# Two-layer graph network with a residual LayerNorm: one-input variance, the output's moments beside layer 2's, and layer 1's transposes inside the projections of layer 2

## The edit

`veps` was a `scalar_tensor_tensor` of two tensors in SBUF (`eps_units` and a column of `moments`). It becomes a `tensor_scalar` with one tensor input, in which the variance is the second operand as a per-partition scalar; for the output it is a plain addition of the epsilon. The output's group (`y`, `bn_stats`, `bn_aggr`, and now a `veps` and a `neg_mean` of its own) moves on VectorE from between layer 1's LayerNorm instructions to just ahead of layer 2's group, behind layer 2's mask. On GpSimd layer 1's deviation becomes one column wide and layer 2's two, and on ScalarE the output rows are written right behind layer 2's `normed`. On TensorE the three transposes of layer 1's `normed` move from ahead of layer 2's projections into them, behind the project step with index 6.

```diff
@@ -102,7 +102,7 @@
         proj_split = [sb(f"proj_split{k}", [P, 2, 2, D], F32R) for k in (1, 2)]
         gathered = [sb(f"gathered{k}", [P, D]) for k in (1, 2)]
         normed = [sb(f"normed{k}", [P, D]) for k in (1, 2)]
-        stats6 = [sb(f"stats6_{k}", [P, 2, 6]) for k in (1, 2)]
+        stats6 = sb("stats6", [P, 3, 6])
         rows = [sb(f"rows{k}", [P, 2, COLS]) for k in (1, 2)]
         scaled = sb("scaled", [P, D])
         shifted = sb("shifted", [P, D])
...
@@ -112,7 +112,7 @@
         moments = [sb(f"moments{k}", [P, 2, 2]) for k in (1, 2)]
         neg_mean = [sb(f"neg_mean{k}", [P, 2]) for k in (1, 2)]
-        eps_units = [sb(f"eps_units{k}", [P, 2, 2]) for k in (1, 2)]
+        eps_units = [sb(f"eps_units{k}", [P, 2]) for k in (1, 2)]
         veps = [sb(f"veps{k}", [P, 2]) for k in (1, 2)]
         rstd = [sb(f"rstd{k}", [P, 2]) for k in (1, 2)]
         nbias = [sb(f"nbias{k}", [P, 2]) for k in (1, 2)]
...
@@ -322,7 +321,8 @@
                 return nc.tensor.matmul(p_proj[:, which, 0:D], hT[k][:, slot, st, c, :],
                                         w[:, k, which, mv, c, :], start=(n == 0), stop=(n == 8))
-            def project_and_score(i, k, b, slot, other, b_other, slot_other, b_before, b_gather=None):
+            def project_and_score(i, k, b, slot, other, b_other, slot_other, b_before, b_gather=None,
+                                  b_normed=None):
...
@@ -345,6 +345,8 @@
                         step = score_step(other, slot_other, n // 2)
                         if n // 2 == C - 1:
                             step.then_inc(s_parts[other], 1)
+                    if b_normed is not None and live(i, b_normed) and n == 6:
+                        transpose_normed(b_normed)
                     if b_gather is not None and n == 16:
                         gather(k, b_gather)
...
@@ -380,6 +382,13 @@
                 last.then_inc(s_gather[k], 1)
+            def transpose_normed(b):
+                done(pe, s_normed[0], b)
+                for c in range(C):
+                    last = nc.tensor.transpose(p_gather[0][:, c * P:(c + 1) * P],
+                                               normed[0][:, c * P:(c + 1) * P], ident[:])
+                last.then_inc(s_normedT, 1)
             pe.wait_ge(s_setup, 5)
             pe.wait_ge(s_ident_r, 1)
             project_and_score(-1, 1, -3, 1, 0, 0, 0, -1)
...
@@ -392,14 +401,7 @@
                 project_and_score(i, 0, i, p, 1, i - 2, p, i - 3)
                 if live(i, i - 3):
                     gather(1, i - 3)
-                if live(i, i - 1):
-                    done(pe, s_normed[0], i - 1)
-                    for c in range(C):
-                        last = nc.tensor.transpose(p_gather[0][:, c * P:(c + 1) * P],
-                                                   normed[0][:, c * P:(c + 1) * P], ident[:])
-                    last.then_inc(s_normedT, 1)
-                project_and_score(i, 1, i - 2, p, 0, i + 1, q, i)
+                project_and_score(i, 1, i - 2, p, 0, i + 1, q, i, None, i - 1)
                 if live(i, i):
                     done(pe, s_lo[1], i - 1)
...
@@ -409,52 +411,63 @@
         @block.vector
         def _(dve):
-            def normalise_rows(k, b, slot, b_y, slot_y):
-                layer, final = b is not None, b_y is not None
-                if layer:
-                    done(dve, s_gather[k], b)
-                    done(dve, s_diag[k], b)
-                    if k == 1:
-                        done(dve, s_normed[k], b - 1)
-                    nc.vector.scalar_tensor_tensor(
-                        out=gathered[k][:], in0=proj[k][:, SELF, :], scalar=col(rows[k], slot, DIAG),
-                        in1=p_gather[k][:, 0:D], op0=ALU.mult, op1=ALU.add).then_inc(s_whole[k], 1)
-                if final:
-                    done(dve, s_shifted, b_y)
-                    moved(dve, s_xn, b_y, slot_y)
-                    done(dve, s_o, b_y - 1)
-                    nc.vector.scalar_tensor_tensor(out=y[:], in0=shifted[:], scalar=0.0,
-                                                   in1=xn[:, slot_y, :], op0=ALU.max,
-                                                   op1=ALU.add).then_inc(s_y, 1)
-                if layer:
-                    done(dve, s_whole[k], b)
-                    nc.vector.bn_stats(stats6[k][:, LAYER], gathered[k][:]).then_inc(s_stats[k], 1)
-                if final:
-                    done(dve, s_y, b_y)
-                    nc.vector.bn_stats(stats6[k][:, FINAL], y[:]).then_inc(s_y_stats, 1)
-                if layer:
-                    done_apart(dve, s_stats[k], b)
-                    nc.vector.bn_aggr(moments[k][:, LAYER], stats6[k][:, LAYER]).then_inc(s_moments[k], 1)
-                if final:
-                    done_apart(dve, s_y_stats, b_y)
-                    nc.vector.bn_aggr(moments[k][:, FINAL], stats6[k][:, FINAL]).then_inc(s_y_moments, 1)
-                which = slice(FINAL if not layer else LAYER, FINAL + 1 if final else LAYER + 1)
-                last = s_y_only if not layer else s_veps[k]
-                if layer:
-                    done(dve, s_moments[k], b)
-                    done(dve, s_denom2[k], b)
-                if final:
-                    done(dve, s_y_moments, b_y)
+            def row_moments(k, b, slot):
+                done(dve, s_gather[k], b)
+                done(dve, s_diag[k], b)
+                if k == 1:
+                    done(dve, s_normed[k], b - 1)
                 nc.vector.scalar_tensor_tensor(
-                    out=veps[k][:, which], in0=eps_units[k][:, slot, which], scalar=GNN_EPS,
-                    in1=moments[k][:, which, 1], op0=ALU.mult, op1=ALU.add)
-                nc.vector.tensor_scalar(neg_mean[k][:, which], moments[k][:, which, 0], -1.0, None,
-                                        ALU.mult).then_inc(last, 1)
+                    out=gathered[k][:], in0=proj[k][:, SELF, :], scalar=col(rows[k], slot, DIAG),
+                    in1=p_gather[k][:, 0:D], op0=ALU.mult, op1=ALU.add).then_inc(s_whole[k], 1)
+                done(dve, s_whole[k], b)
+                nc.vector.bn_stats(stats6[:, k], gathered[k][:]).then_inc(s_stats[k], 1)
+                done_apart(dve, s_stats[k], b)
+                nc.vector.bn_aggr(moments[k][:, LAYER], stats6[:, k]).then_inc(s_moments[k], 1)
+            def row_variance(k, b, slot, s_last):
+                done(dve, s_moments[k], b)
+                done(dve, s_denom2[k], b)
+                nc.vector.tensor_scalar(veps[k][:, LAYER:LAYER + 1], eps_units[k][:, slot:slot + 1], GNN_EPS,
+                                        moments[k][:, LAYER, 1:2], ALU.mult, ALU.add)
+                nc.vector.tensor_scalar(neg_mean[k][:, LAYER:LAYER + 1], moments[k][:, LAYER, 0:1], -1.0, None,
+                                        ALU.mult).then_inc(s_last, 1)
+            def output_moments(b, slot):
+                done(dve, s_shifted, b)
+                moved(dve, s_xn, b, slot)
+                done(dve, s_o, b - 1)
+                nc.vector.scalar_tensor_tensor(out=y[:], in0=shifted[:], scalar=0.0,
+                                               in1=xn[:, slot, :], op0=ALU.max,
+                                               op1=ALU.add).then_inc(s_y, 1)
+                done(dve, s_y, b)
+                nc.vector.bn_stats(stats6[:, 2], y[:]).then_inc(s_y_stats, 1)
+                done_apart(dve, s_y_stats, b)
+                nc.vector.bn_aggr(moments[1][:, FINAL], stats6[:, 2]).then_inc(s_y_moments, 1)
+            def output_variance(b):
+                done(dve, s_y_moments, b)
+                nc.vector.tensor_scalar(veps[1][:, FINAL:FINAL + 1], moments[1][:, FINAL, 1:2], OUT_EPS, None,
+                                        ALU.add)
+                nc.vector.tensor_scalar(neg_mean[1][:, FINAL:FINAL + 1], moments[1][:, FINAL, 0:1], -1.0, None,
+                                        ALU.mult).then_inc(s_y_veps, 1)
+            def normalise_layer1(i, q):
+                row_moments(0, i - 1, q)
+                row_variance(0, i - 1, q, s_veps[0])
+            def normalise_layer2(i, q):
+                row_moments(1, i - 3, q)
+                row_variance(1, i - 3, q, s_veps[1])
+            def normalise_output(i, p):
+                output_moments(i - 4, p)
+                output_variance(i - 4)
             def add_bias(k, b, sides_too):
...
@@ -521,10 +532,11 @@
             def iteration(i, p):
                 q = 1 - p
                 if after_last_graph(i):
-                    normalise_rows(1, i - 3, q, None, 0)
-                if live(i, i - 1) or live(i, i - 4):
-                    normalise_rows(0, i - 1 if live(i, i - 1) else None, q,
-                                   i - 4 if live(i, i - 4) else None, p)
+                    normalise_layer2(i, q)
+                if live(i, i - 1):
+                    normalise_layer1(i, q)
+                if live(i, i - 4) and not live(i, i - 2):
```

(69 more changed lines are left out.)

## What the kernel has to compute

```python
def layer(h, params):                      # twice, over x of shape (128 graphs, 128 nodes, 384)
    wl, b_l, ws, b_s, wr, b_r, g, beta = params
    u = jnp.einsum('bid,bjd->bij', h, h) / temper
    a = jax.nn.softmax(u, axis=-1)
    delta = a * adjacency_matrix
    attn = delta / (jnp.sum(delta, axis=-1, keepdims=True) + 1e-10)
    hl = h @ wl.T + b_l
    hs = h @ ws.T + b_s
    hr = h @ wr.T + b_r
    diag_a = jnp.diagonal(attn, axis1=1, axis2=2)
    ctx = einsum(attn * upper, hl) + diag_a[..., None] * hs + einsum(attn * lower, hr)
    mean = ctx.mean(-1, keepdims=True)
    var = ctx.var(-1, keepdims=True)
    o = (ctx - mean) / jnp.sqrt(var + 1e-12) * g + beta
    return (jax.nn.relu(o), None)
...
return _layernorm(x + layer2(layer1(x)))   # this one with eps 1e-5, no gain or shift
```

## Baseline

| what | value |
|---|---|
| median of 3 runs | 1752.2 us (1751.63 to 1754.78) |
| span of the profiled execution | 1751.1 us |
| TensorE matmul busy | 1700.1 us, 97% |
| VectorE busy | 1549.8 us, 89% |
| GpSimd busy | 1383.5 us, 79% |
| ScalarE busy | 960.6 us, 55% |
| chain that ended last | VectorE 38%, GpSimd 29%, issue 21%, ScalarE 9%, TensorE 2% |
| its longest lines | `veps` 13%, `rstd` 9%, `y` 7%, `shifted` 7%, `scaled` 7%, stats 7% |

### Its profile

How to read it: one execution, slowest core, us unless ns; L and a number is a source line. 1 busy time by engine, 2 the same in 40 slices (tenths; PEclk the granted TensorE clock), 3 DMA queues, 4 the chain that set the end, 5 groups by cost and what they waited for, 6 DMA issues and landing times.

```text
span 1751.1 us, 34427 instructions
## 1 busy us (share of the span) xinstructions
PE 1700.1 (97%) x10112; PEld 1649.2 (94%) x10112; DVE 1549.8 (89%) x4122; ACT 960.6 (55%) x2310; POOL 1383.5 (79%) x1930
## 2 busy tenths in 40 slices
PE   7999999999999999999999999999999999999995
PEld 7999999999999999999999999999999999999995
DVE  6888988888988898888889888989898989888996
ACT  5555555555555555555555555555555555555553
POOL 3787888887888778887888787888788887888885
PEclk9999999999999999999999999999999999999997
DMA  4121111111111111121112111211111111111111
GB/s 162 46 60 49 55 52 57 51 54 54 55 55 49 56 53 55 49 60 49 55 49 60 49 55 50 60 51 54 54 56 53 52 57 53 55 49 59 50 45 38
DMA packets 93904, 97.62 MB, mean 56 GB/s; under 512 B 10688, under 2 KB 92864, under 8 KB 93888
## 3 DMA queue, kind: packets, MB, share of 16 engines
q1 hardware_dynamic: 93888, 97.43, 18.2%
HBM read 72.22 MB, written 25.17 MB: 56 GB/s over the span
## 4 chain that ended last, share of the span: by engine, by line
DVE 38%; POOL 29%; issue 21%; ACT 9%; PE 2%; DVEq 1%; POOLq 1%; DMA 0%; ACTq 0%; SPq 0%
DVE veps L453 13%; POOL rstd L688 9%; DVE y L431 7%; POOL shifted L228 7%; POOL scaled L224 7%; DVE stats L436 7%; ACT normed L602 5%; ACT p_score L585 3%; DVE gathered L423 3%; POOL nbias L691 3%; DVE moments L442 2%; DVE neg_mean L456 2%; PE p_proj L322 2%; DVE moments L445 1%; POOL attnT_split L682 1%
## 5 line engine op out<-in xcount | busy, mean ns | idle before, releaser
L322 PE MATMUL p_proj<-w,hT_layer 128*128 128x384 f32 x6912 | 1409.2, 345 | 0.6 <-DVE w L500 0.6
L322 PEld LDWEIGHTS p_proj<-w,hT_layer 128*128 128x128 f32 x6912 | 1155.6, 189 | 9.3 <-DVE w L500 1.0
L602 ACT ACTIVATE normed<-gathered,nbias,rstd 128x384 f32<-128x384 f32 x256 | 181.4, 709 | 722.1 <-POOL nbias L691 722.1
L218 POOL TENSOR_TENSOR proj_split<-proj,proj_split 128x768 fp32r<-128x768 f32 x252 | 464.1, 1842 | 5.3 <-issue 5.3
L453 DVE SCALAR_TENSOR_TENSOR veps<-eps_units,moments 128x1 f32<-128x1 f32 (+1 forms) x259 | 330.6, 1276 | 21.4
L377 PE MATMUL p_gather<-proj_split,attnT_split 128*128 128x384 f32 x1536 | 310.9, 337 | 9.0 <-DVE proj_split L218 3.5
L682 POOL TENSOR_TENSOR attnT_split<-attnT,attnT_split 128x256 fp32r<-128x256 f32 x256 | 189.8, 741 | 126.5 <-DVE rows L485 123.1
L377 PEld LDWEIGHTS p_gather<-proj_split,attnT_split 128*128 128x128 f32 x1536 | 271.8, 189 | 9.6 <-issue 7.3
L466 DVE TENSOR_TENSOR proj<-p_proj,bias_all 128x768 f32<-128x768 f32 x256 | 241.5, 943 | 4.6 <-PE p_proj L322 4.6
L316 PE MATMUL p_score<-hT_layer 128*128 128x256 f32 x768 | 216.0, 283 | 5.0 <-POOL hT_layer L707 5.0
L596 ACT ACTIVATE proj_split<-proj 128x768 fp32r<-128x768 f32 x256 | 212.7, 831 | 0.0
(11 more groups left out here) (47 smaller groups left out, 1630.8 us busy)
## 6 DMA issues: line engine op xcount, KB each, us to landing
xt_raw<-xT SPq DMA_DIRECT2D x128, 192.0 KB, 2.4
xn<-x SPq DMA_DIRECT2D x128, 192.0 KB, 2.5
out<-o SPq DMA_DIRECT2D x128, 192.0 KB, 1.9
adj_layer<-adj SPq DMA_DIRECT2D x256, 64.0 KB, 1.9
w_raw<-WT SPq DMA_DIRECT2D x6, 576.0 KB, 7.5
bias_all<-bias SPq DMA_DIRECT2D x2, 576.0 KB, 9.1
gain<-gain_row SPq DMA_DIRECT2D x1, 192.0 KB, 9.5
shift<-shift_row SPq DMA_DIRECT2D x1, 192.0 KB, 10.6
```

What stands on the lines that cost most here:

```text
L218: op.tensor_tensor(proj_split[k][:, LO], proj[k][:, UP:LOW + 1, :], proj_split[k][:, HI].bitcast(F32), ALU.subtract).then_inc(s_proj_lo[k], 1)
L322: return nc.tensor.matmul(p_proj[:, which, 0:D], hT[k][:, slot, st, c, :], w[:, k, which, mv, c, :], start=(n == 0), stop=(n == 8))
L602: nc.scalar.activation(rows_out, rows_in, ACT.Identity, bias=nbias[k][:, which:which + 1], scale=rstd[k][:, which:which + 1]).then_inc(s_r ...
```

## Forecast, written ahead of the run

A 13.3 us ring through GpSimd, ScalarE and VectorE was taken as the bound; minus 0.3, nothing, and minus and plus 0.3 us gave about 13.0, net 0.25 times 125: 31 off 1752.2, or 1721 us, 8 in 10 between 1704 and 1737.

## On the chip

The edit saved 2.4% of the run time.

The changed kernel takes 1710.9 us (median; 1709.0 to 1711.6) beside 1752.9 us for the kernel before: a ratio of 0.9759, 95% interval 0.9746 to 0.9773, so 42 us or 2.4% faster. The forecast was 1721 us with a range of 1704 to 1737 us.

The account below looks back on a forecast made before the run.

Parts of the forecast that it names:

- a ring through GpSimd, ScalarE and VectorE: Closed loop from layer 1's low halves through layer 2's LayerNorm, exponential, mask and sides: 13.3 us an iteration, cut to about 13.0.
- That the transposes' place gives little: TensorE, layer 1 transposes: moving them alone would gain little, as the loop through GpSimd, ScalarE and VectorE must shrink too.
- TensorE's gap of 0.51 us: TensorE's weight loads for layer 1's transposes wait for `normed`: 38.1 us in 74 iterations; at most 64 us to gain.
- The handoffs, minus 0.3 us: From `veps` to `rstd` in both layers: 0.17 us each, both gone once one-input `veps` finishes before GpSimd's L218.
- still fits: VectorE's longer layer 2 group has room, as `veps` loses some 1.6 us a busy iteration that nobody else takes.
- `y` against GpSimd, plus and minus 0.3 us: GpSimd's L699 of layer 2's half gives back 0.3 us; `y` meeting layer 1's sides costs 0.3 us.
- The two-column `rstd` that moved from layer 1 to layer 2: The pair of deviations changes layer: 0.709 against 0.542 us, plus 0.17 and minus 0.17, nothing in sum.
- The net, 0.25 us an iteration: Whole kernel: saving left after all terms, times 125 iterations, 31 us off 1752.2 us.
- the cut below that by TensorE's own stream: TensorE's own work lies at about 13.0 us too; three transposes inside it cost an estimated 0.1 us more than in the gap.

## Afterwards

### Why the prediction was right, and what was mis-sized

**The cause.** The kernel before ran at the pace of a ring through GpSimd, ScalarE and VectorE, of which TensorE was only a follower. In it, GpSimd's `rstd` came 0.18 us (layer 1) and 0.16 us (layer 2) after the end of GpSimd's own low-half subtraction ahead of it (the handoff below), because VectorE's `veps`, with two SBUF inputs, couldn't finish while GpSimd ran that subtraction: layer 2's averaged 1732 ns for one element per partition, and 214 ns once it had one tensor input. The change brought these handoffs to -0.04 and 0.07 us, 0.31 us less in sum, and the iteration from 13.42 to 13.06 us; over 128 graphs that would be 46 us, and 42 us were measured (where the other 4 us lie is open). The one-input form alone, in the kernel before, gave 1721.1 us (ratio to the kernel before 0.9803). The whole change with the two-input form put back took 1733.7 us (0.9877) against 1710.9 us (0.9759): layer 2's handoff came back, but not layer 1's, as moving the output's group lets layer 1's `veps` start before the subtraction. The one-input form in layer 2 alone, in the kernel before, gave 1732.3 us (0.9864), with layer 2's handoff gone and layer 1's as it was.

**That the transposes' place gives little.** The prediction said that TensorE's gap of 0.51 us in front of the transposes only mirrored the ring, so that moving them alone would gain little. Right: moved alone they left the kernel at 1753.8 us (ratio 0.9991, 0.9982 to 1.0001), with 34.7 us of TensorE's 38.1 us of waits reappearing at the start of layer 2's projections; put back in the changed kernel they left it at 1711.8 us (0.9755) against 1710.9 us (0.9759).

**The handoffs, minus 0.3 us.** The prediction said that `rstd`'s waits for VectorE, 0.17 us each in the two layers, would both go. Right in sum, measured 0.31 us, but not evenly: layer 1's fell by 0.22 us and layer 2's by 0.09 us only. In the changed kernel `neg_mean` of layer 2 ends only 0.06 to 0.10 us before the subtraction, behind the output's five instructions, which now stand ahead of its group, and `rstd` follows it by about 0.15 us. So the statement that VectorE's longer group "still fits" was nearly but not wholly so; that this lateness is what keeps the 0.11 us is read from timelines and no run isolates it. With the two-input form put back, `neg_mean` ends 0.08 us after the subtraction and `rstd` again follows it by about 0.15 us, so the handoff follows `neg_mean`. In the kernel before `rstd` follows it by 0.08 us; there it waits for one signal of VectorE, and in the changed kernel layer 2's waits for two, the output's and its own. Whether the second wait makes the difference is open. With the one-input variance and a single-column `neg_mean` in the kernel before, where the output's group stays with layer 1, both handoffs are at -0.04 us and the kernel takes 1704.0 us.

**`y` against GpSimd, plus and minus 0.3 us.** The prediction said that moving `y` frees one GpSimd instruction and holds another. Right. GpSimd's denominator instruction behind layer 2's sides fell from 0.57 to 0.27 us on average, and the sides' subtraction of layer 1, which `y` now overlaps, rose from 0.74 to 1.00 us. The two-column `rstd` that moved from layer 1 to layer 2 cancelled as said: 709 and 542 ns before, 699 and 546 ns after.

**The net, 0.25 us an iteration: too small.** It was 0.36 us. The ring's terms themselves were nearly right: -0.31, -0.30 and +0.26 us make -0.35 us, where the prediction had -0.3 us. The step that failed is the cut below that by TensorE's own stream, which the prediction put at about 13.0 us and set against a pace of 13.3 us. 13.3 us is only an iteration away from the loop's boundary, and those fell to 12.93 us; the mean was 13.42 us and fell to 13.06 us. TensorE's iteration less its recorded waits was 12.90 us on average before and 12.94 us with the transposes moved alone, so inside the projections they cost it 0.04 us; the prediction had 0.1 us, for which it named no row. In the changed kernel it was at most 12.99 us. That left at least 0.43 us of room below 13.42 us, and the ring's whole gain came through: 42 us, where 125 times 0.25 us had given 31. That the ring still sets the pace with the transposes ahead of the projections is seen from two kernels in which TensorE runs in the same order: the changed one with the transposes put back took 1711.8 us (0.9755), and the kernel before with the one-input `veps` and a single-column `neg_mean`, whose handoffs are 0.10 us shorter in sum, 1704.0 us (0.9711). But TensorE is close behind: in the changed kernel it shows a wait in 21 of some 76 iterations, 4.9 us in 1000 us. The forecast of 1721 us was 10 us too slow, inside its range.

**What the prediction took for granted.** It looked only at the number of inputs. A one-input `neg_mean` of two columns is held all the same: it averaged 747 ns while GpSimd subtracted, against 144 ns for one column. In the changed kernel every such instruction has one column, and the question never arose. VectorE's `bn_stats`, with one input, took its usual 0.56 us in the middle of the subtraction. `gathered`, with one input in SBUF and one in PSUM, started 0.03 us ahead of it and took its usual 0.61 us beside it; none starts inside one between 400 and 1400 us. The Trainium skill, "SBUF — State Buffer", section "SBUF: two separate sides", describes a pair of ports that VectorE and GpSimd share as an exclusive lock: the instruction that starts first has it to its end, and it concerns VectorE instructions in a 2-port mode, or with two SBUF inputs against a GpSimd instruction that reads SBUF. The traces of the kernel before agree: the two-input `veps` ended 0.00 to 0.03 us after GpSimd's subtraction, `y` 0.40 to 0.42 us after the one that it met, and GpSimd's denominator instruction, held by `y`, took 0.57 us instead of 0.27 us. "VectorE: DVE Perf Modes" in the Trainium skill, section "Mode 2×_2P — use both read ports for one tensor", gives such a mode to a `tensor_scalar` in SBUF whose outermost dimension longer than one is even, or odd and equal in source and destination. Two columns are such a dimension, and one column has none. No row names the mode of an instruction, so that this is the reason is not shown; the hold of two columns and not of one agrees with it.

**What the change could have left out.** The one-input `veps` and a single-column `neg_mean` in the kernel before took 1704.0 us (ratio 0.9711, 0.9695 to 0.9727), against 0.9759 (0.9746 to 0.9773) for the whole change. Of the three parts of the change, the one-input variance alone, in the kernel before, gave 34 us. The other two with the two-input form in both layers gave 22 us, as moving the output's group frees layer 1's handoff too; but it delays layer 2's. So the parts overlap, and their gains don't add. The transposes' place makes no difference that the runs can tell.

### What to carry to other kernels

When the busiest engine waits a little in every iteration, look for a closed ring of the other engines with the same period before moving the instruction that waits: moved alone, the wait here came back under another name, 34.7 us of 38.1 us. When a tiny instruction ends each time together with its neighbour engine's large one, suspect that it is held by it; it is the late signal behind it that costs time, not its busy time (260 us less of VectorE gave 42 us). Write per-row scalars that VectorE makes beside a busy GpSimd with one tensor input and one column at a time, and look at the width as well as the number of inputs.

### What the runs showed of the hardware that was not expected

A `tensor_scalar` from SBUF to SBUF with one tensor input is held by GpSimd's `tensor_tensor` when it writes two elements per partition and is not when it writes one: 747 ns (x76) against 144 ns (x154 in the run with single columns). The two-column one ended 0.01 to 0.04 us after GpSimd's subtraction in every iteration between 400 and 1400 us. Two one-column instructions in its place took the kernel from 1721.1 to 1704.0 us, or from a ratio of 0.9803 to one of 0.9711.
